# Turning the input by VectorE in 32x32 squares and block transfers, in place of TensorE transposes

**Profile.** The page is one execution under the profiler, slowest core; times in us unless marked ns, Lnnn a source line. Parts: engine busy times, 40 slices in busy tenths (PEclk is TensorE's granted clock), DMA queues, the critical chain, the costliest instruction groups (busy, mean ns, idle before and its releaser), DMA issues.

```text
span 1415.5 us, 25554 instructions
## 1 busy us (share of the span) xinstructions
PE 1383.3 (98%) x9307; PEld 1281.7 (91%) x9307; DVE 1093.7 (77%) x2658; ACT 718.4 (51%) x1548; POOL 55.1 (4%) x51
## 2 busy tenths in 40 slices
PE   5799999999999999999999999999999999999998
PEld 4698999999999999999999999999998999999997
DVE  7777878787787877878787787877878778787764
ACT  5355545545455545555455554555555455555543
POOL 6100000000000000000000000000000000000000
PEclk9899999999999999999999999999999999999999
DMA  4313314132231332314223141332313322141230
GB/s 144 101 46 96 98 43 142 53 107 86 68 119 46 107 104 85 98 32 132 78 93 97 55 134 46 107 97 88 96 37 108 104 89 93 41 144 58 74 108 31
DMA packets 97436, 123.19 MB, mean 87 GB/s; under 512 B 11040, under 2 KB 64288, under 8 KB 97312
## 3 DMA queue, kind: packets, MB, share of 16 engines
q1 hardware_dynamic: 97312, 121.56, 27.2%
HBM read 103.69 MB, written 17.83 MB: 86 GB/s over the span
## 4 chain that ended last, share of the span: by engine, by line
PE 93%; DVE 3%; DMA 2%; SPq 1%; issue 1%; ACT 0%; POOL 0%; DVEq 0%
PE ps L841 9%; PE ps L843 9%; PE ps L842 9%; PE ps_acc L994 8%; PE ps_acc L990 8%; PE ps_acc L992 8%; PE ps L969 7%; PE ps L970 7%; PE ps L971 7%; PE ps_acc L925 5%; PE ps_acc L926 5%; PE ps_acc L927 5%; PE ps L873 4%; DMA xp<-in_x 2%; PE ps L866 2%; SPq L393 1%
## 5 line engine op out<-in xcount | busy, mean ns | idle before, releaser
L990 PE MATMUL ps_acc<-dn_hi,h_hi 128*128 128x256 f32 x1024 | 293.7, 287 | 2.9 <-DVE h_lo L733 2.9
L994 PE MATMUL ps_acc<-dn_hi,h_lo 128*128 128x256 f32 x1024 | 290.1, 283 | 0.0
L992 PE MATMUL ps_acc<-dn_lo,h_hi 128*128 128x256 f32 x1024 | 289.7, 283 | 0.0
L537 ACT ACTIVATE prob<-ps,neg_max 128x128 f32<-128x128 f32 (+7 forms) x128 | 95.1, 743 | 248.8 <-DVE neg_max L756 248.0
L990 PEld LDWEIGHTS ps_acc<-dn_hi,h_hi 128*128 128x128 f32 x1024 | 195.3, 191 | 9.6 <-DVE h_lo L733 3.5
L992 PEld LDWEIGHTS ps_acc<-dn_lo,h_hi 128*128 128x128 f32 x1024 | 195.5, 191 | 6.1
L994 PEld LDWEIGHTS ps_acc<-dn_hi,h_lo 128*128 128x128 f32 x1024 | 195.5, 191 | 0.0
L733 DVE TENSOR_TENSOR h_lo<-hid,h_hi 128x512 fp32r<-128x512 f32 x256 | 175.5, 685 | 5.5 <-ACT h_hi L508 1.8
L508 ACT ACTIVATE h_hi<-hid 128x512 fp32r<-128x512 f32 x256 | 158.7, 628 | 37.2 <-DVE hid L727 33.6
L925 PE MATMUL ps_acc<-v_hi,pt_hi 128*128 128x256 f32 x576 | 163.9, 285 | 1.7 <-DVE pt_lo L673 1.7
L927 PE MATMUL ps_acc<-v_hi,pt_lo 128*128 128x256 f32 x576 | 162.8, 283 | 0.0
(11 more groups left out here) (124 smaller groups left out, 3086.0 us busy)
## 6 DMA issues: line engine op xcount, KB each, us to landing
gates<-gate_scratch SPq DMA_DIRECT2D x512, 128.0 KB, 2.9
xres<-in_x SPq DMA_DIRECT2D x64, 256.0 KB, 4.5
out<-xres SPq DMA_DIRECT2D x64, 256.0 KB, 5.1
xp<-in_x SPq DMA_DIRECT2D x15, 1024.0 KB, 6.4
xres<-in_keys SPq DMA_DIRECT2D x1, 1024.0 KB, 8.2
gate_scratch<-gate_t SPq DMA_DIRECT2D x16, 64.0 KB, 1.6
xp<-in_x SPq DMA_DIRECT2D x1, 768.0 KB, 4.8
hid<-in_values SPq DMA_DIRECT2D x1, 512.0 KB, 9.2
```

The lines of the kernel that those rows point to most:

```text
L990: nc.tensor.matmul(to, hi, dn_hi[:, hc], start=opens and t == 0, stop=False, skip_group_check=True)
L992: nc.tensor.matmul(to, hi, dn_lo[:, hc], start=False, stop=False, skip_group_check=True)
L994: ins = nc.tensor.matmul(to, lo, dn_hi[:, hc], start=False, stop=closes, skip_group_check=True)
```

**Timings so far.**

- time, median of 3 runs: 1412.15 us (1411.76 to 1418.92)
- the profiled execution: its time, its span: 1417.62 us, 1415.5 us
- TensorE (PE) busy: 1383.3 us, 98%
- VectorE (DVE) busy: 1093.7 us, 77%
- ScalarE (ACT) busy: 718.4 us, 51%
- GpSimd (POOL) busy: 55.1 us, 4%
- DMA, hardware queue: 97312 packets, 27.2% of 16 engines' span
- chain that ended last: PE 93%, DVE 3%, DMA 2%, SyncE's queue 1%, issue 1%
- : 
- 88 us in the middle (700 to 788), about one row: PE, DVE, ACT busy: 88.00, 69.14, 44.77 us
- granted TensorE clock, DMA share there: 1.00, 0.28

**Task.**

```python
xn = _layernorm(x)
q, k, v = xn @ Wq, xn @ Wk, xn @ Wv
scores = jnp.where(causal, (q @ k.T) / sqrt(256), -inf)
attention = softmax(scores) @ v
sel_probs = sigmoid(xn @ expert_sel.T)
# the four largest, divided by their sum, are the gates; the others are zero
hidden = relu(einsum('btd,edh->bteh', xn, keys))
experts = sum over e of gate[e] * (hidden[e] @ values[e])
out = x + attention + experts
```

**Change tried.** In rows 1 to 15 `T` is replaced by four steps. `TV`: VectorE transposes each 32x32 square of a normalised pair in its place into a new buffer `blocks`, and SyncE issues sixteen transfers within SBUF that carry the squares to their place in `xp` (32 partitions, 4 pieces of 32 elements on each). `TH`: ScalarE rounds the pair from `xp` into `xt_hi`. `TL`: VectorE takes the remainder into `xt_lo`, and the difference of the halves into `xp`. `blocks` holds one pair. The waits on `T` become waits on `xt_low`. The copy of half a pair to `xp` by ScalarE falls away. The three lists of work are in another order, and SyncE walks the list as well, where it had a loop of its own. The core of the diff (the lists of the first row are left out; `RING` jobs of row 0 stay as they were):

```diff
 ROW = """
-Q3 P01 K0 M+04 Q2 P06 P02 W0 S0 E0 U0 H0 P05 I0 A-7 N+0 Z0 L0 O0 R-3 PT00 S1 P03 P07 U1 E1 Y0 I1 U2 T+0 H1 Z1 L1 D0
-H2 A0 P04 J0 PT10 S2 N+1 D1 E2 L2 I2 P11 M+48 K1 V+0 A1 T+1 Z2 P16 W1 U3 D2 P12 U4 PT20 H3 H4 L3 P15 S3 O1 V+2 N+2
-E3 L4 I3 V+1 Z3 D3 P17 Y1 P13 U5 T+2 A2 PT30 H5 P14 D4 L5 J1 S4 U6 E4 D5 H6 N+3 P21 U7 A3 I4 K2 L6 H7 V+5 L7 T+3 P26
-D6 P22 U8 F+ W2 V+4 H8 V+7 L8 P25 P27 D7 O2 Y2 Z4 V+6 PT41 P23 D8 U9 H9 U10 L9 P24 J2 H10 PT40 Q+0 U11 D9 L10 V+3 S5
-P31 C+0 K3 D10 P32 E5 P36 I5 H11 C+1 U12 C+2 W3 Z5 H12 L11 Q+1 A4 PT50 P35 PT51 L12 FH+2 C+3 D11 S6 P37 O3 E6 P33 Y3
-U13 H13 I6 U14 Z6 L13 FH+1 D12 A5 P34 FL+2 J3 G+ PT61 D13 H14 U15 FH+3 FL+1 L14 PT60 H15 S7 FL+3 FH+4 E7 D14 L15 I7
-FL+4 Z7 A6 R2 D15 R0 R1 PT70 PT71
+P01 M+04 K0 Q3 P06 P02 S0 W0 P05 U0 N+0 E0 H0 A-7 O0 I0 TV+0 Z0 L0 P07 R-3 P03 U1 PT00 S1 Y0 H1 L1 E1 I1 D0 U2 Q2
+P04 D1 J0 Z1 H2 L2 A0 U3 PT10 S2 P11 H3 N+1 TV+1 K1 D2 P16 E2 P12 I2 W1 A1 Z2 P15 L3 U4 M+48 PT20 S3 H4 D3 O1 P13 L4
+E3 P17 A2 U5 H5 Y1 I3 L5 D4 N+2 P14 J1 Z3 PT30 TH+0 U6 D5 TH+1 TV+2 U7 H6 P21 L6 S4 K2 H7 A3 E4 TL+0 N+3 I4 P26 D6
+P22 W2 U8 Z4 L7 V+1 P25 PT41 TL+1 PT40 D7 H8 L8 O2 TV+3 S5 TH+2 V+0 TL+2 P23 E5 U9 I5 A4 P27 H9 Y2 U10 L9 V+4 D8 Z5
+H10 P24 J2 L10 U11 V+5 V+3 PT50 TH+3 D9 TL+3 H11 L11 PT51 V+2 F+ P31 D10 K3 V+7 V+6 P32 U12 H12 C+0 P36 W3 FH+2 L12
+S6 P35 FL+2 O3 D11 P37 C+1 E6 P33 I6 FH+1 Z6 A5 U13 H13 Y3 C+2 PT61 PT60 FH+3 U14 L13 D12 P34 C+3 H14 S7 E7 J3 L14
+U15 D13 FL+1 FH+4 I7 H15 FL+3 A6 L15 D14 G+ Z7 FL+4 R2 Q+0 PT70 PT71 D15 R0 R1 Q+1
...
+SQUARE = 32
+MOVES = (P // SQUARE) ** 2
...
-def turned(r, first, last):
-
-    return max(job_done("T", r, j) for j in range(first, last))
+def turned(engine, first_row, later, r, pairs):
+
+
+    if r == 0:
+        engine.wait_ge(first_row, max(job_done("T", 0, j) for j in pairs))
+    else:
+        engine.wait_ge(later, NBLK * (r - 1) + max(pairs) + 1)
...
+        blocks = sb("blocks", [P, DC, PAIR // P, P])
...
+        def xt_raw(j):
+
+            return xp[:, 2 * j:2 * j + 2].rearrange("p t (c s) -> p (t c s)", c=1).rearrange("p (c s) -> p c s", c=DC)
...
+            def move_squares(r, j):
+
+                sp.wait_ge(squares, NBLK * (r - 1) + j + 1)
+                for a in range(P // SQUARE):
+                    for b in range(P // SQUARE):
+                        here, there = slice(a * SQUARE, (a + 1) * SQUARE), slice(b * SQUARE, (b + 1) * SQUARE)
+                        to = xt_raw(j).rearrange("p c (t s) -> p (c t) s", t=2)[there, :, here]
+                        of = blocks[:].rearrange("p c t s -> p (c t) s")[here, :, there]
+                        sp.dma_start(to, of).then_inc(moved, 16)
+
+            first_loads()
+            for step in WORK:
+                kind = step[0]
+                if kind == "TV":
+                    move_squares(*step[1:])
+                elif kind == "FL" and step == LOWS[4 * step[1] + 3] and step[1] + 1 < NB:
+                    sp.wait_ge(sum_lo, 4 * (step[1] + 1))
+                    load_ahead(step[1] + 1, slice(0, NT), xp_in)
+                elif kind == "R":
+                    store(*step[1:])
+                elif kind == "U":
+                    r, u = step[1:]
+                    if u == NU - 4 and r + 1 < NB:
+                        write_gates(r + 1)
                     next_gates(r, u)
-                if r:
-                    store(r - 1, 3)
-                    for k in (2, 0, 1, 3):
-                        next_residual(r - 1, k)
-                for u in range(4, 12):
-                    next_gates(r, u)
-                if r + 1 < NB:
-                    write_gates(r + 1)
-                for u in range(12, 16):
-                    next_gates(r, u)
-                if r + 2 < NB:
-                    sp.wait_ge(sum_lo, 4 * (r + 2))
-                    load_ahead(r + 2, slice(0, NT), xp_in)
-                for k in (2, 0, 1):
-                    store(r, k)
-            store(NB - 1, 3)
+                    if r and 4 <= u < 8:
+                        next_residual(r - 1, u - 4)
...
+            def round_turned(r, j):
+                act.wait_ge(moved, 16 * MOVES * (NBLK * (r - 1) + j + 1))
+                copy(xt_hi[:, r % 2, :, j * PAIR:(j + 1) * PAIR], xt_raw(j)).then_inc(xt_high, 1)
...
-                dve.wait_ge(ring_free, turned(r, 0, NBLK))
+                turned(dve, ring_free, xt_low, r, range(NBLK))
...
+            def turn_squares(r, j):
+                n = NBLK * (r - 1) + j
+                dve.wait_ge(xn_ready, NT * r + 2 * j + 2)
+                if n:
+                    dve.wait_ge(moved, 16 * MOVES * n)
+                nc.vector.transpose(blocks[:], xp[:, 2 * j:2 * j + 2].rearrange("p t (c s) -> p c t s", c=DC)
+                                    ).then_inc(squares, 1)
+
+            def take_turned(r, j):
+
+                n, raw_t = NBLK * (r - 1) + j + 1, xt_raw(j)
+                dve.wait_ge(xt_high, n)
+                at = (slice(None), r % 2, slice(None), slice(j * PAIR, (j + 1) * PAIR))
+                nc.vector.tensor_tensor(xt_lo[at], raw_t, xt_hi[at].bitcast(F32), ALU.subtract).then_inc(xt_split, 1)
+                dve.wait_ge(xt_split, n)
+                nc.vector.tensor_tensor(raw_t[:, 1], raw_t[:, 1], raw_t[:, 0], ALU.subtract).then_inc(xt_low, 1)
 
...
-                    pe.wait_ge(ring_free, job_done("T", r, t // 2))
-                    if job == ("V", 0, 0):
```

More of the change, by code:

```diff
@@ L44 @@
 FRONT = """
-X0 N3 T0 X1 N2 XS T3 T1 T2 V1 V7 B0 V6 V5 B1 F B2 V4 V0 V2 V3 B3 C0 C1 B4 B5 C2 C3 Q0 B6 FH2 B7 Q1 Q3 Q2 G
+T1 N3 T0 X0 N2 X1 XS V2 V3 T3 V1 T2 V0 B0 F V7 B1 V5 V6 B2 V4 C0 C1 B3 B4 C2 B5 B6 C3 Q0 Q1 B7 Q2 B8 Q3 FH2 G FH1
 """
 FIRST = """
-B8 S0 FH1 E0 FH3 FL2 FL1 I0 FL3 Z0 FH4 P01 P06 FL4 W0 PT00 S1 P05 P02 O0 U0 E1 H0 I1 P03 U1 A0 L0 Z1 P07 Y0 PT10 U2
-H1 S2 P04 D0 L1 J0 E2 I2 Z2 A1 P11 H2 M+04 M+48 N+0 D1 K1 L2 PT20 P16 U3 W1 H3 S3 P15 L3 N+2 D2 P12 U4 O1 T+0 E3 D3
-H4 P13 U5 I3 H5 P17 L4 L5 Z3 N+1 V+1 Y1 A2 T+2 D4 PT30 D5 U6 P14 J1 H6 L6 S4 N+3 P21 D6 U7 K2 P26 E4 P22 H7 U8 T+3
@@ L51 @@
[L51 to L54, removed]
+S0 FL2 P01 P06 FH3 E0 I0 Z0 FL1 FH4 W0 FL3 FL4 PT00 S1 P05 P02 O0 P03 E1 I1 Z1 U0 U1 A0 H0 L0 PT10 S2 H1 P07 Y0 L1
@@ new lines @@
+U2 D0 E2 I2 P04 Z2 M+04 H2 L2 J0 N+0 A1 TV+0 D1 PT20 P11 K1 U3 S3 D2 H3 P16 E3 P12 A2 N+1 W1 L3 I3 U4 M+48 Z3 H4 P15
+O1 PT30 D3 L4 P13 TV+1 U5 H5 P17 Y1 S4 L5 U6 D4 E4 H6 I4 N+2 Z4 P14 A3 TH+0 D5 J1 L6 U7 PT40 P21 PT41 D6 K2 TV+2 P22
+P26 TL+0 H7 W2 U8 H8 L7 S5 N+3 TH+1 P25 O2 E5 TL+1 D7 I5 L8 P23 U9 P27 Y2 V+0 A4 Z5 TV+3 H9 V+3 PT51 L9 D8 P24 J2
+U10 TH+2 PT50 V+1 V+2 U11 D9 H10 L10 TL+2 H11 L11 S6 P31 D10 K3 P32 TH+3 TL+3 E6 P36 U12 F+ W3 H12 V+6 V+7 I6 P35
+L12 FH+2 V+5 FL+2 V+4 Z6 C+0 Q+1 O3 C+1 P37 A5 FH+1 FH+3 FL+1 Y3 PT60 D11 P33 U13 PT61 P34 C+2 H13 L13 J3 FL+3 D12
@@ L55 @@
+FH+4 U14 S7 Q+0 D13 H14 L14 U15 E7 H15 A6 D14 I7 FL+4 C+3 L15 Z7 PT71 G+ PT70 R2 D15 R0 R1
 """
 ROW = """
-Q3 P01 K0 M+04 Q2 P06 P02 W0 S0 E0 U0 H0 P05 I0 A-7 N+0 Z0 L0 O0 R-3 PT00 S1 P03 P07 U1 E1 Y0 I1 U2 T+0 H1 Z1 L1 D0
-H2 A0 P04 J0 PT10 S2 N+1 D1 E2 L2 I2 P11 M+48 K1 V+0 A1 T+1 Z2 P16 W1 U3 D2 P12 U4 PT20 H3 H4 L3 P15 S3 O1 V+2 N+2
-E3 L4 I3 V+1 Z3 D3 P17 Y1 P13 U5 T+2 A2 PT30 H5 P14 D4 L5 J1 S4 U6 E4 D5 H6 N+3 P21 U7 A3 I4 K2 L6 H7 V+5 L7 T+3 P26
-D6 P22 U8 F+ W2 V+4 H8 V+7 L8 P25 P27 D7 O2 Y2 Z4 V+6 PT41 P23 D8 U9 H9 U10 L9 P24 J2 H10 PT40 Q+0 U11 D9 L10 V+3 S5
@@ L107 @@
 ROUNDED = {job: n for n, job in enumerate(job for job in RING if job[0] != "G")}
+FIRST_V, FIRST_Q = (next(job for job in RING if job[0] == kind) for kind in "VQ")
 PRODUCTS = [piece for piece in WORK if piece[0] == "P"]
@@ L331, in build @@
         xn_ready = sem("xn_ready")
+        squares = sem("squares")
+        moved = sem("moved")
+        xt_high = sem("xt_high")
+        xt_split = sem("xt_split")
+        xt_low = sem("xt_low")
         ring_full = sem("ring_full")
@@ L424, in _ @@
                              values.rearrange("(c p) n -> p c n", p=P)[:, chunks]).then_inc(dn_in[n], 16)
[L425 to L434, removed]
             def store(r, k):
@@ L445, in next_residual @@
                 load_residual(r + 1, k)
-            for r in range(NB):
-                for u in range(4):
-                    next_gates(r, u)
-                if r:
-                    store(r - 1, 3)
-                    for k in (2, 0, 1, 3):
-                        next_residual(r - 1, k)
-                for u in range(4, 12):
-                    next_gates(r, u)
-                if r + 1 < NB:
-                    write_gates(r + 1)
-                for u in range(12, 16):
-                    next_gates(r, u)
-                if r + 2 < NB:
-                    sp.wait_ge(sum_lo, 4 * (r + 2))
-                    load_ahead(r + 2, slice(0, NT), xp_in)
-                for k in (2, 0, 1):
-                    store(r, k)
@@ L465, in _, with first_loads @@
-            store(NB - 1, 3)
+            def first_loads():
+                sp.wait_ge(experts_lo, 5)
```

(25 more changed lines are left out.)

**Estimate beforehand.** TensorE was taken to set the pace, busy for all 88.00 of a row's 88 us. 1412.15 - 26.4 = 1385.8 us, with 3 us given back for delayed chains: 1389 us, between 1380 and 1430.

**Outcome.** Slower: a run takes 19.4% more time than it did.

The changed kernel takes 1690.95 us (median of 4 runs, 1687.72 to 1694.16) against 1413.2 us before on the same chip: 1.194 times as long, with a 95% interval of 1.1901 to 1.198. That is 278 us more, where 24 us less were forecast.

What follows compares the result with a forecast made beforehand.

Steps and rivals of the forecast that it cites:

- What leaves TensorE: 16 input transposes in each of 15 rows leave TensorE's stream, 0.44 us per four, 26.4 us, all on the path.
- VectorE's pass: VectorE gains one pass over 128x512, estimated at 0.69 us, 2.8 us per row, so 72 of 86 us.
- The price of a pair's transfers: SyncE's sixteen issues hold its queue 6.5 to 9.5 us a pair; squares ready 10 to 13 us after the transpose.
- What the 128-byte pieces might cost: In SyncE's queue, pieces might make each transfer hold it 1.8 us, 115 us per row, kernel about 2000 us.
- So at most the fourth pair is late, by a us or two, mostly absorbed: Between TV+3 and TH+3, 26 steps (10.8 us) and more for other pairs cover the squares' 10 to 13 us.
- The way to the other side: SyncE becomes the limit: about 2000 us at 1.8 us an issue, about 1450 at 1.0; slower given 0.16.

**Why the prediction was wrong.**

The prediction had the gain right and missed what took it away. The main cause of the loss is SyncE's queue: sixteen issues for each pair's squares, on top of its other transfers, are more than it can send in the stretch of the row in which the squares are needed. With four issues for the same bytes the kernel took 1514 us in place of 1691 us. The second cause is the next row's input load, which the new order puts behind nine other issues of that queue.

**What leaves TensorE: held.** Each four transposes were priced at 0.44 us, 60 times, 26.4 us. A kernel that moves the same bytes in the same 128-byte pieces with four issues per pair in place of sixteen (each piece kept on its partition), and issues the next row's input load ahead of the gates, took 1385.16 us against 1420.03 us before on the same chip, TensorE busy for 86.00 of 86 us; its busy time over the run fell from 1383.3 to 1352.7 us. Of the gain of 34.9 us some 8 lie above the forecast and were not isolated; the order of the work differs as well.

**VectorE's pass: held.** It was put at 0.69 us and took 0.711 us; VectorE went to 71.5 of 86 us, where 72 was forecast.

**The price of a pair's transfers: a little too low.** 6.5 to 9.5 us of queue a pair and 26 to 38 us a row were forecast; it is 16 x 0.644 = 10.3 us at the least and 10.7 us on average, 43 us a row. From transpose to landing 10 to 13 us were forecast, and the first pair of the row looked at took 12.3 us (793.1 to 805.4 us). What the 128-byte pieces might cost was feared in the wrong place: the median issue takes 0.60 us with 16 KB, 0.64 us with 64 KB, 0.57 us with 0.5 KB. It is mostly the number of issues that is paid.

**"So at most the fourth pair is late, by a us or two, mostly absorbed": this step failed, and is the main cause.** This step held that the squares come in time. It set each pair's 10 to 13 us against the steps ahead of its own use, and the whole queue's 26 to 38 us against the whole row. Neither sum is that of the stretch in which the squares fall. From the first pair's transpose to the fourth's use are 124 of 212 steps, some 50 us at TensorE's pace; in them SyncE has to send 64 squares (at least 41.2 us), 16 gate fetches (16 x 0.62 = 9.9 us), four residual loads and a store (5 x 0.55 = 2.8 us), together 54 us, before the last landing. The trace of the changed kernel shows the queue at work without a pause for 56 us there (793.86 to 849.65 us in one row), while in the whole run ScalarE waits 205.6 us in all for squares and VectorE 159.7 us for their single buffer. A late pair also holds up every step behind it, the next transposes among them, so the lateness adds up. With four issues for the same bytes and pieces the kernel took 1514 us in place of 1691 us, 177 us less; with the input load put first in both, 1385 in place of 1620 us, 235 us less. With sixteen issues and 1/32 of the data 160 of those 235 us were still there, and of the other 75 us 56 are the queue's as well, whose issues take a little longer with the data. No run gave the squares a second buffer, so what part of the lateness VectorE's wait for the single one adds is not shown.

**The order of SyncE's other transfers: not looked at.** The prediction priced only what the change adds to the queue. In the new list the gates' transpose (`G+`) stands two steps ahead of the last `FL` step that frees the input buffer, where it stood 17 steps ahead; SyncE takes gate write, eight fetches and input load in that order, so in one row the load went out at 886.03 us, 8 us behind the gate write. The statistics waited for it (133.4 us in all, 24.6 before) and TensorE idled 6.9 us at that row's end. With the load put first the kernel took 1619.65 in place of 1690.95 us; with four issues per pair the same edit gave 129 us (1514 to 1385). The two waits hide each other, so their shares depend on which is taken away first; together they are all of the loss. In that loss is a part that the prediction had no term for: between the changed kernel and the one with both edits (1385 us) TensorE's idle time differs by 212 us, and its busy time for the same 9067 matmuls by 98 us (1450.6 and 1352.7 us), with a granted clock of 0.925 and 0.995.

**The way to the other side** was named, as SyncE becoming the limit, but tied to issues of 1.0 or 1.8 us. It came at 0.64 to 0.67 us an issue, since the limit was that stretch and not the whole row.

The Trainium skill, page "DMA: Bandwidth & Descriptors", section "Rules for kernel authors", advises to coalesce many small transfers, since under 64 KB one pays "mostly overhead"; the runs agree, with 0.57 to 0.64 us of queue for anything from 0.5 to 64 KB. The same page, section "Issuing engines are not separate DMA queues", calls the time to initiate a DMA "usually small relative to the DMA itself". Here it is not: one issue held the queue for 0.60 us of the 1.8 us to its landing, and as landings overlap and issues of one queue do not, a pair's sixteen took 10.7 us of issuing and only 1.2 us more to the landing of the last.

**What to carry to other kernels.**

A queue of transfers is an engine with a rate: sum its issues (here 0.6 to 0.7 us each, for 0.5 to 64 KB) over the stretch between the first producer and the last consumer, with all that shares the queue there, and not over the row or for one transfer alone. When a kernel's order of work is changed, follow each in-order queue once: what now stands ahead of the transfer that the next stage waits for. And before work is moved to a second issuing engine, count what that engine can't do meanwhile: with eight of each pair's sixteen issues moved to ScalarE the kernel took 1783 us in place of 1620 us.

**What the runs showed of the hardware.**

- The median issue took 0.567 us for four pieces of 128 bytes on one partition, 0.601 us for 128 such pieces and 0.641 us for 512 of them. Sixteen in a row took 9.9 us of the first kind and 10.7 us of the second, on average.
- ScalarE did nothing else for 5.99 us, and for 5.17 us at the next pair, while it issued eight transfers; eight that SyncE issued at the same moment as the latter took 5.47 us, and SyncE's median issue stayed at 0.61 us.
- The small pieces were cheap to carry: 122,880 more of them moved the DMA engines' busy share from 27.2% to 35.4% in the kernel with four issues, and TensorE was busy for all of two stretches of 86 us in its middle.
- Where TensorE had idled for 6.9 us at a row's end, the granted clock of the stretch of 9 us in which it began again was 0.68. Over the whole run the mean 128x256 matmul of the down projection (`ps_acc<-dn_hi,h_hi`) rose from 287 ns before to 297 ns after.
